# The own key's score dropped by a second TensorE product, one score per tile, five tiles ahead

**Trace summary.** One profiled execution on the slowest core, in us unless ns is written; L12 is line 12 of the kernel. 1 busy time (PEld: TensorE's weight loads), 2 busy tenths in 40 slices (PEclk: granted clock), 3 DMA queues, 4 the chain that ended last, 5 costly groups with the idle time before them and its releaser, 6 DMA issues.

```text
span 2455.5 us, 46321 instructions
## 1 busy us (share of the span) xinstructions
PE 1961.0 (80%) x11286; PEld 1226.7 (50%) x11286; DVE 2286.7 (93%) x8657; ACT 1778.6 (72%) x3593; POOL 1940.0 (79%) x3140
## 2 busy tenths in 40 slices
PE   3775857788888888888888888888888888888877
PEld 1232335555555555555555555555555555555555
DVE  5664879999999999999999999999999999999996
ACT  2343657777787878777777777777877787778775
POOL 5731657888888888888888788888888888888885
PEclk9887979999999999999999999999999999999999
DMA  1000100000000000000000000000000000000000
GB/s 36 15 6 22 31 5 3 3 12 3 13 2 13 2 13 2 13 2 11 2 13 2 2 13 2 13 2 13 2 13 2 13 2 13 0 13 2 12 3 14
DMA packets 30736, 22.07 MB, mean 9 GB/s; under 512 B 14229, under 2 KB 27291, under 8 KB 30683
## 3 DMA queue, kind: packets, MB, share of 16 engines
q1 hardware_dynamic: 26996, 18.72, 2.9%
q0 software_dynamic: 2048, 2.10, 0.4%
q10 hardware_dynamic: 1639, 0.65, 0.1%
HBM read 15.03 MB, written 2.10 MB: 7 GB/s over the span
## 4 chain that ended last, share of the span: by engine, by line
DVE 56%; PE 12%; issue 7%; POOL 6%; ACT 4%; DVEq 1%; POOLq 0%; SPq 0%; DMA 0%; ACTq 0%
DVE c_largest L1716 15%; DVE c_left L1714 14%; DVE c_left_lesser L1706 6%; DVE c_greater L1704 5%; DVE c_greater L1677 5%; DVE c_greater L1708 5%; DVE c_largest L1718 5%; PE c_ps_o L1138 4%; PE c_ps_s L1119 3%; PE c_ps_t L1126 2%; ACT c_scores L1359 1%; POOL c_lesser L1539 1%; ACT c_expT L1374 1%; PE c_ps_f L1168 1%; POOL c_masked L1638 1%
## 5 line engine op out<-in xcount | busy, mean ns | idle before, releaser
L1138 PE MATMUL c_ps_o<-c_expT,room 128*33 128x128 f32 x5120 | 656.6, 275 | 338.7 <-ACT c_expT L1374 336.6
L1138 PEld LDWEIGHTS c_ps_o<-c_expT,room 128*33 128x33 f32 x5120 | 519.1, 111 | 583.0 <-ACT c_expT L1374 559.3
L1638 POOL TENSOR_TENSOR c_masked<-c_scores,c_masked 128x516 f32<-128x516 f32 x512 | 655.6, 1280 | 27.5 <-ACT c_masked L1364 22.9
L1364 ACT ACTIVATE c_masked<-c_scores,c_shift 128x516 f32<-128x516 f32 x512 | 371.8, 726 | 284.3 <-POOL c_shift L1631 282.8
L1119 PE MATMUL c_ps_s<-c_kT,room 128*128 128x512 f32 x1024 | 547.5, 617 | 1.4 <-ACT c_scores L1359 1.4
L1714 DVE MATCH_REPLACE8 c_left<-c_largest,c_left 128x274 f32<-128x274 f32 x1024 | 435.5, 425 | 0.0
L1716 DVE MAX8 c_largest<-c_left 128x8 f32<-128x274 f32 x1024 | 434.7, 425 | 0.0
L1539 POOL TENSOR_TENSOR c_lesser<-c_both,c_greater 128x258 int32<-128x258 int32 x512 | 375.3, 733 | 59.7 <-DVE c_greater L1677 0.4
L1369 ACT ACTIVATE c_masked<-c_masked,c_shift 128x516 f32<-128x516 f32 x512 | 370.5, 724 | 46.2 <-POOL c_masked L1638 45.3
L1374 ACT ACTIVATE c_expT<-c_ps_t 128x640 f32<-128x640 f32 x512 | 357.1, 698 | 26.6 <-PE c_ps_t L1128 25.9
L1359 ACT ACTIVATE c_scores<-c_ps_s 128x512 f32<-128x512 f32 x512 | 301.1, 588 | 100.3 <-PE c_ps_s L1119 96.3
(11 more groups left out here) (238 smaller groups left out, 2685.2 us busy)
## 6 DMA issues: line engine op xcount, KB each, us to landing
c_w_routed<-in_w_routed SPq DMA_DIRECT2D x64, 129.0 KB, 2.0
c_x_in<-normedT SPq DMA_DIRECT2D x32, 130.0 KB
e_w<-in_w_experts SPq DMA_DIRECT2D x32, 97.0 KB, 1.9
room<-mem_v SPq DMA_DIRECT2D x128, 0.5 KB
out<-c_result SPq DMA_DIRECT2D x15, 128.0 KB, 2.0
hidden<-in_table,token_ids POOLq DMA_INDIRECT x64, 2.5
beta<-in_betas ACTq DMA_DIRECT2D x1, 256.0 KB
gamma<-in_gammas SPq DMA_DIRECT2D x1, 256.0 KB
```

What stands on the lines that cost most here:

```text
L1138: last = nc.tensor.matmul(ps_o[0:HV, j * P:(j + 1) * P], vals[u][:, c, :], expT[j % 2][:, c, :], start=(c == 0), stop=(c == T))
L1364: nc.scalar.activation(masked[j % 2][:, :], scores[u][:, j, :], ACT.Relu, scale=-STEEP, bias=shift[:, j, 1:2]).then_inc(dropped, 1)
L1638: nc.gpsimd.tensor_tensor(masked[j % 2][:, :], scores[u][:, j, :], masked[j % 2][:, :], ALU.subtract) \
```

**Starting point.**

| | us |
|---|---|
| time, median of 3 | 2459.93 |
| profiled execution: its time | 2457.3 |
| profiled execution: span | 2455.5 |
| VectorE busy | 2286.7 (93%) |
| TensorE busy (matmul) | 1961.0 (80%) |
| GpSimd busy | 1940.0 (79%) |
| ScalarE busy | 1778.6 (72%) |

**Reference program.**

```python
scores = jnp.einsum('bhnd,bhsd->bhns', q, k) * hd ** (-0.5) * scale
neg = -jnp.finfo(scores.dtype).max
diag = jnp.arange(n)[:, None] == jnp.arange(s)[None, :]
scores = jnp.where(diag, neg, scores)          # a token does not see its own key
top = jax.lax.top_k(scores, SPARSE_TOPK)[0]    # 32 largest
vk = top[..., -1:]
scores = jnp.where(scores < vk, neg, scores)
attn = jax.nn.softmax(scores, axis=-1)
out = jnp.einsum('bhns,bhsd->bhnd', attn, v)
```

**Patch.** TensorE adds, into the same PSUM accumulation as the score, the product of the identity and a constant 128x128 tile with -2^64 on its diagonal; GpSimd's overwriting of the diagonal goes, and VectorE and GpSimd wait for ScalarE's copy instead. In TensorE's order there is one score per tile, for the fifth tile on from the one turned over, where two stood at the head of each head and none at its last tile. The values of two heads are projected in two halves, at tiles 2 and 3, instead of all at tile 3. The two fills of the lower half of `normedT` (64 rows, and the one row of ones) go from VectorE in setup to GpSimd at the start of the experts' phase. Two of GpSimd's side tasks move to later tiles.

```diff
@@ setup @@
+            nc.gpsimd.memset(t["own_key"][:, :], 0.0).then_inc(cleared, 1)
             nc.gpsimd.memset(t["ones_row"][:, :], 1.0)
             nc.gpsimd.memset(t["minus_half"][:, :], -0.5)
-            pool.wait_ge(cleared, 1)
+            pool.wait_ge(cleared, 2)
+            nc.gpsimd.affine_select(out=t["own_key"][:, :], in_=t["own_key"][:, :], compare_op=ALU.not_equal,
+                                    fill=FILL, base=0, pattern=[[-1, P]], channel_multiplier=1).then_inc(made, 1)
             nc.gpsimd.affine_select(out=t["ident"][:, :], in_=t["ident"][:, :], compare_op=ALU.not_equal,
...
         def _(dve):
             nc.vector.memset(t["mix_qk"][0:D, D:P], 0.0)
             nc.vector.memset(t["mix_qk"][D:P, 0:D], 0.0)
-            nc.vector.memset(t["normedT"][D:P, :], 0.0).then_inc(scaled, 1)
-            dve.wait_ge(scaled, 1)
-            nc.vector.memset(t["normedT"][D:D + 1, :], 1.0).then_inc(ones_set, 1)
-            dve.wait_ge(ones_set, 1)
             dve.wait_ge(loaded, 16 * len(loads))
 
...
@@ experts @@
             nc.tensor.matmul(ps_gates, t["ones_row"][:, :], gate_row[:, :], start=True, stop=True).then_inc(gates_ps, 1)
             pe.wait_ge(ready, 1)
+            pe.wait_ge(below_set, 2)
             pe.sem_inc(y_ps, 2)
...
+            nc.gpsimd.memset(t["normedT"][D:P, :], 0.0).then_inc(below_set, 1)
+            pool.wait_ge(below_set, 1)
+            nc.gpsimd.memset(t["normedT"][D:D + 1, :], 1.0).then_inc(below_set, 1)
+            pool.wait_ge(below_set, 2)
             pool.sem_inc(h_saved, 1)
             with pool.Fori(0, PAIRS) as n:
                 hidden = t["hidden"][:, bass.ds(n * TILES, TILES), :]
...
@@ attention1_ffn: tensor @@
 
-            def project_values(b, hh, first=False):
+            def project_values(b, hh, tiles=range(T), first=False):
 
                 x = t["normedT"][0:D + 1, 0:S] if first else x_in[hh // 4]
                 if not first:
                     pe.wait_ge(staged[hh // 4], b * 16 + 16)
                 two = t["w_vm"][:, hh:hh + 2, :].rearrange("p h c -> p (h c)")
-                for j in range(T):
+                for j in tiles:
                     last = nc.tensor.matmul(ps_v[:, OW + j * 2 * VM:OW + (j + 1) * 2 * VM],
                                             x[:, j * P:(j + 1) * P], two, start=True, stop=True)
-                last.then_inc(values_ps, 1)
+                if T - 1 in tiles:
+                    last.then_inc(values_ps, 1)
 
             def score(b, hh, j):
 
...
                 nc.tensor.matmul(ps_s[j % 2][:, :], qT[hh % H][:, j * P:(j + 1) * P], kT[hh // 4 % 2][:, :],
-                                 start=True, stop=True).then_inc(s_ps, 1)
+                                 start=True, stop=False)
+
+                nc.tensor.matmul(ps_s[j % 2][:, j * P:(j + 1) * P], t["ident"][:, :], t["own_key"][:, :],
+                                 start=False, stop=True).then_inc(s_ps, 1)
 
             def turn_over(n, j):
 
...
                 last_batch = last
-                ahead = not (last and hh >= H - 2)
+                two_more = not (last and hh >= H - 2)
                 last = last and hh == H - 1
-                if not last:
-                    score(b, hh + 1, 0)
-                if not first:
-                    apply(n - 1, 1 - u, T - 1)
-                if not last:
-                    score(b, hh + 1, 1)
-                turn_over(n, 0)
-                side(b, hh * T, first_batch, last_batch)
-                for j in range(1, T):
-                    if not last and j + 1 < T:
+                for j in range(T):
+
+                    if j + 1 < T and not last:
                         score(b, hh + 1, j + 1)
+                    elif j + 1 == T and two_more:
+                        score(b, hh + 2, 0)
                     if j == 1:
                         pe.wait_ge(v_copied, n + 1)
                         if not last:
...
                             queries_first(n - 1).then_inc(v_ps, 1)
                         else:
                             pe.sem_inc(v_ps, 1)
-                    if ahead and u == 0 and j + 1 == T:
+                    if j == 3 and u == 0 and two_more:
+                        project_values(b + (hh + 2) // H, (hh + 2) % H, (2, 3))
+                    if j:
+                        apply(n, u, j - 1, turns)
+                    elif not first:
+                        apply(n - 1, 1 - u, T - 1)
+                    turn_over(n, j)
+                    if j == 2 and u == 0 and two_more:
                         pe.wait_ge(v_copied, n + 2)
-                        project_values(b + (hh + 2) // H, (hh + 2) % H)
-                    apply(n, u, j - 1, turns)
-                    turn_over(n, j)
+                        project_values(b + (hh + 2) // H, (hh + 2) % H, (0, 1))
                     side(b, hh * T + j, first_batch, last_batch)
 
             pe.sem_inc(pv_done, O_CREDIT)
...
             for j in range(T):
                 score(0, 0, j)
+            score(0, 1, 0)
             pe.wait_ge(made, 2)
...
@@ attention1_ffn: gpsimd @@
         @block.gpsimd
         def _(pool):
-            def exclude_self(b, hh, j):
-
-                own = scores[hh % 2][:, j, j * P:(j + 1) * P]
-                pool.wait_ge(s_copied, score_use(b, hh, j) + 1 + S_CREDIT)
-                pool.sem_inc(gate["pool"], 1)
-                nc.gpsimd.affine_select(out=own, in_=own, compare_op=ALU.not_equal, fill=FILL, base=0,
-                                        pattern=[[-1, P]], channel_multiplier=1).then_inc(s_ready, 1)
-
             def add_halves(n, u, j):
 
-                pool.wait_ge(s_ready, n * T + j + 1)
+                pool.wait_ge(s_copied, n * T + j + 1 + S_CREDIT)
...
                     ffn_step(b - 1, at)
-                if at in (19, 21, 22, 23):
-                    scale_head(b, 0, (19, 21, 22, 23).index(at))
+                if at in (19, 23, 25, 27):
+                    scale_head(b, 0, (19, 23, 25, 27).index(at))
...
@@ attention1_ffn: vector @@
                     dve.sem_inc(gate["dve"], 1)
-                dve.wait_ge(s_ready, n * T + j + 1)
+                dve.wait_ge(s_copied, n * T + j + 1 + S_CREDIT)
                 nc.vector.tensor_tensor(greater[:, j, 0:HALF], scores[u][:, j, 0:HALF], scores[u][:, j, HALF:SK], ALU.max) \
```

More of the change, by code:

```diff
@@ L73, in tower @@
         t["ident"] = sb("ident", [P, P])
+        t["own_key"] = sb("own_key", [P, P])
         t["ones_row"] = sb("ones_row", [1, P])
@@ L135, in setup @@
         ids_loaded, gathered = sem("ids_loaded"), sem("gathered")
-        mixed, scaled, copied, ones_set = sem("mixed"), sem("scaled"), sem("copied"), sem("ones_set")
+        mixed, scaled, copied = sem("mixed"), sem("scaled"), sem("copied")
         block = ctx.enter_context(nc.Block())
@@ L174, in _ @@
             nc.gpsimd.memset(t["ident"][:, :], 0.0).then_inc(cleared, 1)
+            nc.gpsimd.memset(t["own_key"][:, :], 0.0).then_inc(cleared, 1)
             nc.gpsimd.memset(t["ones_row"][:, :], 1.0)
             nc.gpsimd.memset(t["minus_half"][:, :], -0.5)
-            pool.wait_ge(cleared, 1)
+            pool.wait_ge(cleared, 2)
+            nc.gpsimd.affine_select(out=t["own_key"][:, :], in_=t["own_key"][:, :], compare_op=ALU.not_equal,
+                                    fill=FILL, base=0, pattern=[[-1, P]], channel_multiplier=1).then_inc(made, 1)
             nc.gpsimd.affine_select(out=t["ident"][:, :], in_=t["ident"][:, :], compare_op=ALU.not_equal,
                                     fill=1.0, base=0, pattern=[[-1, P]], channel_multiplier=1).then_inc(made, 1)
-            pool.wait_ge(made, 1)
+            pool.wait_ge(made, 2)
             pool.wait_ge(ids_loaded, 16)
@@ L192, in _ @@
             nc.tensor.matmul(ps_mix[:, :], wq[:, :], wk[:, :], start=True, stop=True).then_inc(mixed, 1)
-            pe.wait_ge(scaled, 5)
+            pe.wait_ge(scaled, 4)
             for head in range(H):
@@ L220, in _ @@
             nc.vector.tensor_scalar(mem_scale[:, :], mem_scale[:, :], HD ** -0.5, None, ALU.mult).then_inc(scaled, 1)
-            dve.wait_ge(scaled, 3)
+            dve.wait_ge(scaled, 2)
             wq_part = t["w_q"][:, :].rearrange("p (h c) -> p h c", h=H)
@@ L225, in _ @@
                 .then_inc(scaled, 1)
-            dve.wait_ge(made, 1)
+            dve.wait_ge(made, 2)
             for l in range(2):
@@ L229, in _ @@
                                         ALU.add).then_inc(scaled, 1)
-            dve.wait_ge(scaled, 7)
+            dve.wait_ge(scaled, 6)
 def attention0(nc, a, t):
@@ L639, in experts @@
         x3_ready, x3T_ps, x3T_saved = sem("x3_ready"), sem("x3T_ps"), sem("x3T_saved")
-        vals_cleared = sem("vals_cleared")
+        vals_cleared, below_set = sem("vals_cleared"), sem("below_set")
         chain = sem("chain")
@@ L996, in attention1_ffn @@
         values_ps, memory_copied = sem("values_ps"), sem("memory_copied")
```

(4 more changed lines are left out.)

**Estimate beforehand.** The prediction took the sparse attention's loop to be bound by VectorE, busy 792.12 of 800 us. It summed 15 (loop waits) + 5 (setup) - 3 (experts' phase) = 17 us saved, so 2442.5 us, range 2436 to 2451.

**After the run.** Run time went down by 1.1%.

The changed kernel takes 2434.39 us (median of 4 runs, 2433.05 to 2436.12) beside 2460.35 us for the kernel before in the same series: a ratio of 0.9893, 95% interval 0.9876 to 0.991.

A forecast was written before the change was run, and what follows sets the result against it.

The forecast's parts named there:

- Two terms: Forecast for loop and experts' phase: about 15 us of VectorE's waits won, 3 us given back by fills on GpSimd.
- The pairing's wait ends because GpSimd's step is gone and the score comes earlier: In the loop, VectorE's pairing waits 14.3 us in 1600 for GpSimd's diagonal; nearly all of it should go.
- Only VectorE's wait can be won, about 15 us: In the loop, the pairing's wait is about 17 us over 1970 us; 15 us counted as gain.
- the sentence that GpSimd's savings count only where VectorE waits for it: Loop: with VectorE busy 792.12 of 800 us, savings on GpSimd, ScalarE or TensorE count only where VectorE waits for them.
- Without the two fills of `normedT` setup ends 5 us earlier: Setup: without the second fill, 6.88 us on VectorE, the phase should end near 17 instead of 22.25 us.
- The fills on GpSimd cost 3 us: Experts' phase: both fills last 14 to 15.5 us on GpSimd, so the first product starts near 226 instead of 222.88.
- TensorE has room for 0.26 to 0.3 us a tile: Loop: the added product takes some 150 us over 512 tiles, lifts TensorE from 83% to about 90%, and fits its waits.
- the way to slower that the prediction named: Loop: TensorE's 0.3 us delays transposes and ScalarE's copies; one tile in five passing it on gives 2489 us; slower 0.06.

**Why the prediction was wrong.**

The direction was right and the time lay below the range: 26 us were won (2460.35 to 2434.39), 17 were forecast. Two terms were mis-sized, in opposite directions, and in both a VectorE operation beside a GpSimd operation took longer than it was counted. That the time came out within 2 us of the range is partly luck: the loop gave about 16 us more than forecast, and the fills took 10 us of it back. (The sum itself has a slip: 2459.93 less 17 is 2442.9, not 2442.5.)

**The main cause of the gain is the place of the score in TensorE's order.** Before, the first score of a batch (the 32 tiles of one sequence) stood behind the feed-forward product of the tile just turned over; ScalarE, which works in order, stood waiting for scores (77.8 us between 800 and 2300 us, 29.8 of them at the first score of a batch), and what came after it was late for VectorE. With the score a tile earlier ScalarE waits for no score there, and VectorE's search takes 2052.2 instead of 2082.8 us between the starts of its first and last pairing (its first operation on a new score, on the two halves). With the diagonal put back on GpSimd and the new order kept, it took 2057.2 us, so 25.6 of the 30.6 us need no second product (up to about 2.4 of them may belong to moved side tasks). With the second product, and TensorE's order of scores and values as it was before, it took 2105.4 us, 22.6 more than before, and the whole kernel 2488.73. So the product alone is a loss, and in the new order it adds the last 5.0 us. With the values projected in one piece again the search took 2052.3 us: the halves bring it nothing.

- *The pairing's wait ends because GpSimd's step is gone and the score comes earlier.* The earlier score was enough: with GpSimd's step back, the pairings waited 9.1 us, all at the start of the phase, as in the changed kernel (8.9).
- *Only VectorE's wait can be won, about 15 us.* The wait was sized well: over the whole kernel it fell by 17.3 us. The step that failed is the sentence that GpSimd's savings count only where VectorE waits for it. GpSimd also made VectorE's own pairings longer: 430 ns a piece before, 408 after, 11.3 us over 512 pairings. That was busy time in the profile, in no list of waits, and I took the 99% busy share as the floor. Counted in the loop, without the time in which a pairing overlaps the operation before it, the pairings fell by 13.6 us (180.8 to 167.2) and VectorE's idle time by 17.0 (19.7 to 2.7): together the 30.6 us.
- *Without the two fills of `normedT` setup ends 5 us earlier.* The next phase's first VectorE operation came 5.75 us earlier. Right.
- *The fills on GpSimd cost 3 us.* They cost 12.9 us from the start of the experts' phase to the first pairing; this step failed too. Their length was right (6.92 us each, 13.8 in all), and what they hold up was wrong: not the first product by its wait on the fills, but the choice of the experts, whose rows are sent off at its end, since a VectorE operation of 0.17 us took 6.87 beside one fill and one of 0.22 us took 5.75 beside the other. With the fills back on VectorE in setup the choice took 4.1 us again instead of 17.2, and the span fell from 2431.0 to 2425.8 us although setup was longer. With the fills left on GpSimd, and the small operations taking two tensors instead of a tensor and a scalar, the choice took 4.4 us and the first product waited for the second fill, 10.8 us earlier than in the changed kernel; from the start of the phase to the first pairing it was then 2.2 us longer than before, near the 3 forecast.
- *TensorE has room for 0.26 to 0.3 us a tile.* The two matmuls took 0.38 us, more than that; its busy share went from 83% to 89%, and in the new order there was room. In TensorE's old order the way to slower that the prediction named came about in kind, ScalarE's in-order copies held up by the product. That the kernel took 2488.73 us where I had given 2489 is chance: VectorE waited 27.0 us more than in the changed kernel, and its pairings, which the forecast left alone, took 23.9 us more.

Both misses are of one kind. The Trainium skill, page SBUF — State Buffer, section "Who interferes with whom", says that a two-input VectorE operation contends with a GpSimd instruction that reads SBUF, that an operation like `tensor_scalar` can take a two-port mode which contends with GpSimd, and that the second one to issue blocks until the first has finished. The traces agree in the main: the pairing that met a GpSimd operation ended 0.29 us after it (0.58 us for it instead of 0.41), and the two small operations by a scalar ended within 0.03 us of the fills. In one case they do not: 15 pairings of the kernel before ran inside a GpSimd operation of about 1.04 us that reads two tensors of 128x4, and took their usual 0.40 us. The same section says that the two-input form does not contend with a GpSimd instruction that only writes; the operations of 0.15 and 0.17 us beside a fill of 6.92 us agree with that.

What stays open: whether the two moved side tasks have a share of the 25.6 us was bounded by the pairings on one tile, not tried by itself; and why the small GpSimd operation does not hold a pairing.

**What to carry to other kernels.**

An engine that looks 99% busy can still give up time: compare the mean of each of its groups with the median and the shortest instance (430, 407 and 396 ns for the pairing before), and look at what the other engine was doing beside the long ones. Before moving a long GpSimd operation off one path, list the small VectorE operations that will run beside it, and their form. Here a product that removes another engine's step paid only where the score was already there when it was wanted (2052.2 us for the search, against 2105.4 in the old order); put the producer early in its in-order queue first, then add work to it.

**What the runs showed of the hardware.**

- A GpSimd fill of 6.92 us, which reads nothing, held VectorE's tensor-and-scalar operation on SBUF for its whole length (6.87 us for 64x16 elements). Reciprocals, maxima and two-tensor operations ran beside fills at their usual 0.13 to 0.20 us.
- Fill time hardly depended on the number of partitions: 64 rows of 8192 and one row of 8192 took 6.92 us each on GpSimd, and 6.88 us on VectorE in setup.
- Of VectorE's search only the pairing (the operation with two inputs at its start) changed with GpSimd's timing: 408 to 454 ns on average over these kernels. In the changed kernel, the one with the diagonal back on GpSimd and the one with TensorE's old order, whose pairings took 208.8, 213.8 and 232.7 us in all, the maximum and removal operations between first and last pairing each kept their sums to within 0.3 us (counting the time not overlapped by the operation before).
